# A Mamba and mixture-of-experts layer on one core: variances combined on GpSimd, the router's bias as a fifth product, and a new table of places

## Chip, cores and metric

The kernel runs on one core of a Trainium2 chip. The metric is the device time of one execution in microseconds (us), lower is better. PE is TensorE, DVE is VectorE, ACT is ScalarE, POOL is GpSimd, SP is SyncE, whose queue issues most of the DMAs.

## What is computed

The reference, cut to what matters here. The input is 8 sequences of 1024 tokens with 512 features, all in fp32; there are 16 states per feature, 4 convolution taps and 8 experts, of which each token uses two.

```python
def _layernorm(x):
    m = jnp.mean(x, axis=-1, keepdims=True); v = jnp.var(x, axis=-1, keepdims=True)
    return (x - m) / jnp.sqrt(v + 1e-5)

def mamba(x):                                   # on _layernorm(x)
    x_ssm, z = jnp.split(x @ in_proj_w.T, 2)
    x_conv = _silu(causal_conv(x_ssm, conv_w) + conv_b)
    Bm, Cm, delta = split(x_conv @ x_proj_w.T); delta = softplus(delta)
    h = exp(delta * A) * h + delta * Bm * x_conv        # for each token in turn
    y = sum_n(h * Cm) + D_param * x_conv
    return (y * _silu(z)) @ out_proj_w.T

def moe(tokens):                                # on _layernorm(x)
    logits = tokens @ router_w.T + router_b
    top_p, top_i = top_k(softmax(logits), 2)
    w = top_p / (sum(top_p) + EPS)
    return sum_k(w[k] * (tokens @ expert_w[top_i[k]]))

x = x + mamba(_layernorm(x)); x = x + moe(_layernorm(x))
```

## The kernel before

The tokens are cut into 16 blocks of 512, two to a sequence. A block's iteration consists of 64 places; at each place stands the scan of one state n (of 16) over one group c of 128 features (of 4), so place = 4n + c. For a scan ACT makes the decay (an exponential into a PSUM bank, line 930), POOL makes the product u of x and the state's row of B (line 785; one instruction serves the scans of two places and stands at every even place), and DVE runs the scan (line 1069). PE transposes the scanned states (h_T, line 1255), and DVE (for the first state ACT) adds them, weighted by C, to acc (h_sum, line 1077).

Between the scans stand the side steps of three neighbours in the pipeline. For the block whose scan has just ended: load_res (the residual x, SP), y_T (PE, line 1317), y_skip (DVE, line 1126), y_gate (POOL, line 809), out_project and out_project_end (PE, two halves of a product, lines 1240 and 1244), residual with the statistics of the second norm (DVE, lines 1134 to 1139), rstd2 (POOL), norm2 (ACT), norm2_T (PE), router (PE, line 1235), gate_logits (DVE, lines 1144 to 1148), gate_top, gate_weights, rank, row_of, weigh, scatter. For the block that is scanned next: load_x, norm_stat (DVE, lines 1085 and 1088), norm_rstd (POOL, lines 769 to 775), norm_apply (ACT), norm_T, project, the convolution, silu, z_project and the steps of delta and B. For older blocks: the tiles of the experts (rows_load on SP, rows_T and the two halves expert and expert_end on PE, with evictions on ACT and rows_store on SP) and the combination (fetch and store on SP, gather on POOL, line 885). Of the tiles of two blocks, 23, the 12 first come in an odd iteration and 11 in the next even one; the twelfth has places of 64 and more, which reach into the even block. In odd blocks from the third on DVE also makes the table of a new group of experts (new_group, from line 1194, place 6).

The order is written out by hand: tables (COMBINE, POST, PREP, EXPERTS and others for the last blocks) give each side step a place with a fraction. Every engine goes through the same list of steps and runs those that are its own, in this order, so the tables fix the order on each engine and on SP's queue, but not the times; these follow from semaphores. Within a place the scan's own steps come first, then the side steps by their fraction. load_b, which fetches a state's row of B into b_ring (two rows), stands on SP at every fourth place for the state that follows.

The steps around the change: norm_stat runs bn_stats, which leaves count, mean and sum of squares of the even and of the odd elements, and then bn_aggr, which combines them to mean and variance. norm_rstd takes two tiles of 128 tokens at a time: it adds epsilon, raises to the power −0.5, negates the mean and multiplies. The second norm has the same two steps. gate_logits adds the bias to the router's product, which frees the PSUM bank, then finds the eight largest logits and their places. The eight PSUM banks are shared by decays, h_T and the side products; a decay or product waits until the bank that it was given is free.

## Time and profile before

| what | value |
| --- | --- |
| three runs | median 2778.48 us (2769.5 to 2797.36) |
| the profiled execution | 2768.58 us, span 2766.5 us |
| PE busy | 2313.6 us (84%) |
| DVE busy | 2273.5 us (82%) |
| POOL busy | 1809.8 us (65%) |
| ACT busy | 1488.8 us (54%) |
| chain that ended last | PE 33%, DVE 24%, POOL 15%, issue 14%, ACT 11%, DMA 2% |

The span runs from the first to the last instruction of the profiled execution; its own time is 2.1 us longer. The shares are means over a prologue of some 60 us, sixteen blocks of 136 to 168 us, and a tail of some 203 us without scans. The chain of waits follows the work that ended last back through what released it; its shares say on which engines that path ran, not how busy they were.

### The profile page before, as it was taken

Reading aid. Unit: us, or ns where it says so; the run is one execution under the profiler, and the core shown is the slowest. Engines: PE = TensorE matmul, PEld = TensorE weight load, DVE = VectorE, ACT = ScalarE, POOL = GpSimd, SP = SyncE. Lnnn points to the kernel's source line nnn. Section 1 sums busy time; section 2 is a strip of 40 time slices with the busy share of each in tenths; the row PEclk is TensorE's granted clock in tenths of the full one; section 3 lists DMA queues with packets and bytes.
Section 4 is the critical chain, followed back from the end, with each engine's and each line's share of the span. In section 5 each row is a group of like instructions: output and inputs, shape, how many; then the busy total and the mean of one; then the engine's idle time right before and its main releaser. Section 6 shows DMA issues by size and latency. Waiting matters only on the chain.

```text
span 2766.5 us, 34600 instructions
## 1 busy us (share of the span) xinstructions
PE 2313.6 (84%) x9510; PEld 1336.4 (48%) x9510; DVE 2273.5 (82%) x3144; ACT 1488.8 (54%) x2417; POOL 1809.8 (65%) x1418
## 2 busy tenths in 40 slices
PE   5668777798979889798988889798987989798886
PEld 2435353554545454454545455454544545454432
DVE  3899999899899989898999979898899989888200
ACT  3554646465654746565564656556574656545221
POOL 2556767557576767768676766767686676669442
PEclk8878788799989999898999989899999999999998
DMA  3873412324233434435343444534444353456875
GB/s 121 277 264 95 155 59 58 96 77 134 73 122 112 138 118 116 132 111 145 114 146 103 123 132 109 145 104 148 115 121 128 105 155 107 126 153 183 217 209 152
DMA packets 192570, 366.27 MB, mean 132 GB/s; under 512 B 22912, under 2 KB 22912, under 8 KB 192384
## 3 DMA queue, kind: packets, MB, share of 16 engines
q1 hardware_dynamic: 144272, 263.26, 29.8%
q0 software_dynamic: 28672, 67.13, 11.3%
q10 hardware_dynamic: 19440, 33.69, 3.4%
q8 instruction: 83, 1.36, 0.2%
q14 instruction: 103, 0.84, 0.1%
HBM read 212.73 MB, written 151.26 MB: 132 GB/s over the span
## 4 chain that ended last, share of the span: by engine, by line
PE 33%; DVE 24%; POOL 15%; issue 14%; ACT 11%; DMA 2%; SPq 0%; DVEq 0%; POOLq 0%; another core or an unknown queue 0%; ACTq 0%
DVE h L1069 13%; PE bank L1240 12%; PE bank L1244 11%; POOL u L785 9%; PE bank L1255 7%; DVE acc L1077 6%; ACT bank L930 4%; PE bank L1235 3%; DVE xc L1100 2%; ACT L930 1%; ACT xc L982 1%; POOL row_scratch L872 1%; PE bank L1317 1%; POOL row_scratch L870 1%; POOL x_out L885 1%
## 5 line engine op out<-in xcount | busy, mean ns | idle before, releaser
L785 POOL TENSOR_TENSOR u<-xc,b_ring 128x1024 f32<-128x1024 f32 x512 | 1230.2, 2419 | 644.4 <-DVE h L1069 434.9
L930 ACT ACTIVATE bank<-dt,neg_a 128x512 f32<-128x512 f32 x1024 | 701.6, 689 | 799.4 <-DVE h L1069 686.4
L1255 PE MATMUL bank<-ident,h 128*128 128x128 f32 x4096 | 643.4, 292 | 240.5 <-DVE h L1069 137.5
L1255 PEld LDWEIGHTS bank<-ident,h 128*128 128x128 f32 x4096 | 511.2, 150 | 559.4 <-DVE h L1069 206.2
L1069 DVE TENSOR_TENSOR_SCAN h<-bank,h_last,u 128x512 f32<-128x512 f32 x512 | 652.7, 1276 | 93.8 <-ACT bank L930 52.6
L1077 DVE SCALAR_TENSOR_TENSOR acc<-bank,ct,acc 128x512 f32<-128x512 f32 x960 | 696.5, 726 | 7.7 <-PE bank L1255 7.5
L1069 DVE TENSOR_TENSOR_SCAN h<-bank,u 128x512 f32<-128x512 f32 x512 | 620.9, 1215 | 92.8 <-ACT bank L930 54.6
L1240 PE MATMUL bank<-w_exp,xeT 128*128 x764 | 381.6, 623 | 43.5 <-ACT xeT L1038 20.5
L1244 PE MATMUL bank<-w_exp,xeT 128*128 x764 | 362.1, 596 | 0.0
L1240 PE MATMUL bank<-xnT,w_in 128*128 128x512 f32 x512 | 257.4, 627 | 9.2 <-DVE acc L1077 3.6
L1244 PE MATMUL bank<-xnT,w_in 128*128 128x512 f32 x512 | 242.3, 596 | 0.0
L1240 PEld LDWEIGHTS bank<-w_exp,xeT 128*128 128x128 f32 x764 | 134.0, 194 | 173.8 <-issue 173.8
L1244 PEld LDWEIGHTS bank<-w_exp,xeT 128*128 128x128 f32 x764 | 136.7, 192 | 127.1 <-issue 127.1
L1100 DVE SCALAR_TENSOR_TENSOR xc<-bank,w_conv,xc 128x511 f32<-128x511 f32 (+2 forms) x192 | 140.8, 740 | 19.1 <-ACT edge L968 17.7
L885 POOL DMA_INDIRECT x_out<-result_scratch,rows_of x88 | 143.5, 1630 | 16.0 <-issue 11.7
L1038 ACT ACTIVATE xeT<-bank 128x512 f32<-128x512 f32 x191 | 111.3, 584 | 51.0 <-PE bank L1255 45.5
L1240 PEld LDWEIGHTS bank<-xnT,w_in 128*128 128x128 f32 x512 | 93.1, 200 | 92.9 <-issue 77.0
L1240 PE MATMUL bank<-w_out,sz 128*128 128x512 f32 x256 | 132.6, 644 | 1.2 <-DVE acc L1077 0.9
L1255 PE MATMUL bank<-ident,xe 128*128 128x128 f32 x660 | 106.4, 286 | 27.3 <-DMA xe<-row_scratch 26.6
L1244 PEld LDWEIGHTS bank<-xnT,w_in 128*128 128x128 f32 x512 | 90.9, 192 | 79.4 <-issue 79.4
L1045 ACT ACTIVATE ye<-bank 128x512 f32<-128x512 f32 x165 | 96.2, 583 | 47.1 <-PE bank L1244 43.9
L1244 PE MATMUL bank<-w_out,sz 128*128 128x512 f32 x256 | 120.4, 592 | 0.0
(149 smaller groups left out, 2193.1 us busy)
## 6 DMA issues: line engine op xcount, KB each, us to landing
b_ring<-b_scratch SPq DMA_DIRECT2D x256, 256.0 KB
xe<-row_scratch SPq DMA_DIRECT2D x165, 256.0 KB
result_scratch<-ye SPq DMA_DIRECT2D x165, 256.0 KB
row_scratch<-x_out ACTq DMA_DIRECT2D x32, 1024.0 KB, 5.4
x<-in_x SPq DMA_DIRECT2D x66, 256.0 KB, 4.3
x_scratch<-x SPq DMA_DIRECT2D x64, 256.0 KB, 2.4
xn<-in_x SPq DMA_DIRECT2D x62, 256.0 KB, 3.7
x_out<-x_scratch SPq DMA_DIRECT2D x44, 256.0 KB, 4.6
```

The source lines that it names most:

```text
L785: nc.gpsimd.tensor_tensor(out=u[:, at:at + 2, :], in0=xc[:, half, 2 * k:2 * k + 2, :], in1=b_ring[:, n % ROWS:n % ROWS + 1, :].to_broadcas ...
L885: nc.gpsimd.indirect_dma_start(x_out[:, q % 2, :], None, res_dram[g % 3][:, :], bass.IndirectOffsetOnAxis(ap=rows_of[g % 3][:, pos * Q + q ...
L930: nc.scalar.activation(decay_bank(j, n, c)[:], dt[:, half, :], ACT.Exp, scale=neg_a[:, c, n:n + 1]).then_inc(decay_ready, 1)
L1038: nc.scalar.activation(xeT[:, tile % 2], ps[:].rearrange("p (k t) -> p k t", k=C), ACT.Copy).then_inc(free, 1)
L1045: nc.scalar.activation(ye_of(tile), ps[:], ACT.Copy).then_inc(free, 1)
L1069: nc.vector.tensor_tensor_scan(out=h[:, n % 2, c, :], data0=decay_bank(j, n, c)[:], data1=u[:, g % UR, :], initial=first, op0=ALU.mult, op ...
L1077: nc.vector.scalar_tensor_tensor(out=acc[:, q, :], in0=hT_bank(k)[:], scalar=ct[:, ip, q, m:m + 1], in1=acc[:, q, :], op0=ALU.mult, op1=AL ...
L1100: nc.vector.scalar_tensor_tensor(out=xc[:, 1 - half, c, away:T], in0=ps[:, 0:T - away], scalar=w_conv[:, c, EDGE - away:TAPS - away], in1= ...
L1235: last = nc.tensor.matmul(ps, left(k), right(k), start=(k == 0), stop=(k == C - 1))
L1240: nc.tensor.matmul(ps, left(k), right(k), start=(k == 0), stop=False)
L1244: last = nc.tensor.matmul(ps, left(k), right(k), start=False, stop=(k == C - 1))
L1255: last = nc.tensor.transpose(ps[:, k * P:(k + 1) * P], tile(k), ident[:])
```

## The change

Three edits. The aggregation on DVE goes: bn_stats is the only instruction left in each statistic, and POOL combines the even and the odd half of the elements itself, in nine operations instead of four. The router's bias becomes a fifth product of one row into the same bank, and DVE looks for the largest logits and their places in PSUM directly; the bank is free after the second of these. And the tables get new numbers; nearly all of them differ, most by less than two places.

The core of the diff (norm 2 is changed in the same way as norm 1; of the tables only the rows spoken of below stand here):

```diff
     COMBINE = {
-        "gather": [8.8, 12.29, 29.08, 31.46, 41.89, 47.71, 54.7, 60.67],
+        "gather": [15.46, 18.52, 31.63, 33.77, 40.96, 46.13, 55.24, 59.7],
     POST = {
-        "y_T": [4.43, 4.52, 4.87, 4.87],
-        "y_skip": [5.75, 5.85, 7.57, 7.79],
-        "y_gate": [6.67, 6.71, 10.4, 10.55],
-        "out_project": [10.75, 11.89, 14.71, 15.84],
+        "y_T": [4.87, 4.87, 4.93, 4.96],
+        "y_skip": [5.67, 6.6, 7.25, 8.34],
+        "y_gate": [8.48, 9.55, 10, 11.25],
+        "out_project": [10.88, 11.89, 13.76, 14.86],
-        "residual": [12.98, 15.77, 16.24, 18.77],
-        "rstd2": [19.16, 21.93],
-        "store_x1": [9.29, 13.61, 17.19, 19.53],
+        "residual": [13.99, 15.62, 17.84, 18.58],
+        "rstd2": [19.03, 23.93],
+        "store_x1": [12.63, 14.46, 18.86, 22.03],
     PREP = {
-        "load_x": [0, 0.96, 8, 8.36],
-        "norm_stat": [5.92, 7.34, 15.35, 15.62],
-        "norm_rstd": [10.21, 19.08],
-        "norm_apply": [10.01, 10.14, 18.01, 18.99],
+        "load_x": [0, 0, 8, 13.83],
+        "norm_stat": [5.91, 5.94, 14.28, 16.79],
+        "norm_rstd": [8.04, 19.39],
+        "norm_apply": [7.44, 10.95, 19.29, 19.46],
     EXPERTS = {
-        "rows_load": [6.06, 7.2, 8.67, 20.56, 28.6, 34.67, 38.35, 39.62, 47.1, 50.39, 60.45, 62.19],
-        "expert_end": [14.16, 16.45, 20.89, 28.62, 33.06, 35.44, 42.33, 49.08, 56.19, 60.91, 62.38, 68.25],
+        "rows_load": [7.36, 8.98, 13.24, 27.58, 29.01, 33.06, 38.35, 39.62, 46.8, 50.96, 59.71, 62.19],
+        "expert_end": [13.63, 16.58, 21.53, 30.96, 33.06, 35.44, 41.39, 50.08, 56.19, 60.91, 62.38, 69.06],
     POST_END = {
-        "end_load_res": [0.7, 7.69, 8.52, 9.85],
+        "end_load_res": [0.3, 5.1, 7.42, 10.02],
...
-                        nc.gpsimd.tensor_scalar(veps[:, two, :], mv[:, two, 1:2], LN_EPS, None, ALU.add).then_inc(veps_ready, 1)
-                        pool.wait_ge(veps_ready, p * 2 + k + 1)
-                        nc.gpsimd.tensor_tensor(out=rstd[:, two], in0=veps[:, two, 0], in1=minus_half[:], op=ALU.pow).then_inc(rstd_ready, 1)
-                        nc.gpsimd.tensor_scalar(mean[:, two], mv[:, two, 0], -1.0, None, ALU.mult).then_inc(mean_ready, 1)
+                        nc.gpsimd.tensor_tensor(out=stat_sum[:, two, :], in0=stat[:, two, 1:3], in1=stat[:, two, 4:6], op=ALU.add).then_inc(stat_step, 1)
+                        nc.gpsimd.tensor_tensor(out=gap[:, two], in0=stat[:, two, 1], in1=stat[:, two, 4], op=ALU.subtract).then_inc(stat_step, 1)
+                        pool.wait_ge(stat_step, base + 1)
+                        nc.gpsimd.tensor_scalar(veps[:, two], stat_sum[:, two, 1], 4.0 / D, 4.0 * LN_EPS, ALU.mult, ALU.add).then_inc(stat_step, 1)
+                        pool.wait_ge(stat_step, base + 2)
+                        nc.gpsimd.tensor_tensor(out=gap[:, two], in0=gap[:, two], in1=gap[:, two], op=ALU.mult).then_inc(stat_step, 1)
+                        nc.gpsimd.tensor_scalar(mean[:, two], stat_sum[:, two, 0], -1.0, None, ALU.mult).then_inc(mean_ready, 1)
+                        pool.wait_ge(stat_step, base + 4)
+                        nc.gpsimd.tensor_tensor(out=veps[:, two], in0=veps[:, two], in1=gap[:, two], op=ALU.add).then_inc(stat_step, 1)
+                        pool.wait_ge(stat_step, base + 5)
+                        nc.gpsimd.tensor_tensor(out=root[:, two], in0=veps[:, two], in1=minus_half[:], op=ALU.pow).then_inc(rstd_ready, 1)
                         pool.wait_ge(rstd_ready, p * 2 + k + 1)
                         pool.wait_ge(mean_ready, p * 2 + k + 1)
-                        nc.gpsimd.tensor_tensor(out=shift1[:, two], in0=mean[:, two], in1=rstd[:, two], op=ALU.mult).then_inc(shift_ready, 1)
+                        nc.gpsimd.tensor_scalar(rstd[:, two], root[:, two], 2.0, None, ALU.mult)
+                        nc.gpsimd.tensor_tensor(out=shift1[:, two], in0=mean[:, two], in1=root[:, two], op=ALU.mult).then_inc(shift_ready, 1)
...
-                        nc.vector.bn_stats(out=stat[:, q, :], in_=xn_of(p, q)).then_inc(stat_half, 1)
-                        dve.wait_ge(stat_half, p * Q + q + 1)
                         wait(dve, shift_ready, p * 2 + q // 2 - 1)
-                        nc.vector.bn_aggr(out=mv[:, q, :], in_=stat[:, q, :]).then_inc(stat_ready, 1)
+                        nc.vector.bn_stats(out=stat[:, q, :], in_=xn_of(p, q)).then_inc(stat_ready, 1)
...
-                        nc.vector.tensor_tensor(out=logit[:, q, :], in0=ps[:, 0:E], in1=b_router[:], op=ALU.add).then_inc(free, 1)
-                        wait_used(dve, j, ("router", q))
-                        nc.vector.max(top_logit[:, q, :], logit[:, q, :]).then_inc(gate_step, 1)
-                        dve.wait_ge(gate_step, base + 1)
-                        nc.vector.max_index(top_at[:, q, :], top_logit[:, q, :], logit[:, q, :]).then_inc(gate_step, 1)
+                        nc.vector.max(top_logit[:, q, :], ps[:, 0:E]).then_inc(gate_step, 1)
+                        dve.wait_ge(gate_step, r * GATE_STEPS + q + 1)
+                        nc.vector.max_index(top_at[:, q, :], top_logit[:, q, :], ps[:, 0:E]).then_inc(free, 1)
...
-                        product(ps[:, 0:E], lambda k: xn2T[:, k, :], lambda k: w_router[:, k, :]).then_inc(full, 1)
+                        for k in range(C):
+                            nc.tensor.matmul(ps[:, 0:E], xn2T[:, k, :], w_router[:, k, :], start=(k == 0), stop=False)
+                        nc.tensor.matmul(ps[:, 0:E], ones[0:1, 0:1].to_broadcast([1, P]), b_router[0:1, :], start=False, stop=True).then_inc(full, 1)
```

## Rows read from the trace of the kernel before

**Rows 1.** Windows by block: 2, 8 and 9; the first row names the columns.
```profile
core 0: us, PE busy (x) PEld busy (x) DVE busy (x) ACT busy (x) POOL busy (x), PEclk, DMA share, GB/s
341.50:486.70 145.20, 108.00 (x456) 65.44 (x455) 136.84 (x190) 79.79 (x133) 100.55 (x83) 0.83 0.22 69
1279.30:1439.30 160.00, 143.17 (x599) 83.35 (x598) 139.02 (x190) 92.54 (x156) 113.95 (x91) 0.94 0.44 125
1439.30:1598.80 159.50, 136.80 (x583) 79.68 (x581) 145.62 (x203) 92.09 (x146) 112.47 (x86) 0.95 0.43 124
```

**Rows 2.** Windows again: block 8 cut in four stretches, same columns.
```profile
1279.30:1305.60 26.30, 16.87 (x77) 11.73 (x76) 21.77 (x27) 10.74 (x20) 17.79 (x13) 0.71 0.46 138
1305.60:1345.40 39.80, 39.78 (x164) 24.12 (x165) 32.62 (x50) 19.69 (x34) 24.88 (x23) 0.93 0.43 120
1345.40:1380.10 34.70, 33.46 (x148) 19.67 (x147) 32.86 (x51) 18.18 (x34) 22.55 (x28) 1.00 0.34 93
1380.10:1439.30 59.20, 53.05 (x213) 27.84 (x212) 51.77 (x63) 43.93 (x70) 48.73 (x30) 1.00 0.49 141
```

**Rows 3.** Chain of waits, first stretch of block 8: start us, us, what.
```profile
1290.78 1.72 PE bank L1244 x4
1292.50 0.45 PE bank L1317 x4
1305.62 2.80 PE bank L1255 x12
1308.41 2.99 PE bank L1240 x4
```

**Rows 4.** Timeline of POOL, same stretch: start us, us, what, [idle before <-releaser].
```profile
1293.86 2.50 POOL L809 TENSOR_TENSOR sz<-xc,sz 128x512 f32<-128x512 f32 x2 [5.58 <-DVEq L1129]
1298.83 1.61 POOL L885 DMA_INDIRECT x_out<-result_scratch,rows_of  x1 [0.16 <-issue]
1302.91 0.24 POOL L769 TENSOR_SCALAR veps<-mv 128x2 f32<-128x2 f32 x1
1304.43 0.19 POOL L775 TENSOR_TENSOR shift<-mean,rstd 128x2 f32<-128x2 f32 x1
```

**Rows 5.** Timeline of DVE, first stretches of blocks 8 and 9.
```profile
1294.76 0.69 DVE L1085 BATCH_NORM_STATS2 stat<-xn 128x6 f32<-128x512 f32 x1
...
1454.30 1.29 DVE L1194 TENSOR_SCALAR tiles_i<-fill 128x8 int32<-128x8 int32 x1
1471.34 1.28 DVE L1069 TENSOR_TENSOR_SCAN h<-bank,h_last,u 128x512 f32<-128x512 f32 x1 [1.91 <-issue]
```

**Rows 6.** Timeline of POOL, first stretch of block 9, and of block 8 later.
```profile
1464.22 2.50 POOL L809 TENSOR_TENSOR sz<-xc,sz 128x512 f32<-128x512 f32 x2
...
1321.26 4.67 POOL L785 TENSOR_TENSOR u<-xc,b_ring 128x1024 f32<-128x1024 f32 x2 [7.61 <-DMA b_ring<-b_scratch]
```

**Rows 7.** Groups: what, count, total busy us, mean ns, idle before (us).
```profile
L785 POOL TENSOR_TENSOR u<-xc,b_ring 128x1024 f32<-128x1024 f32 x512 | 1230.2, 2419 | 644.4 <-DVE h L1069 434.9 <-DMA b_ring<-b_scratch 204.2 <-ACT x L1008 3.5
L849 POOL TENSOR_TENSOR both<-top_prob 128x4 f32<-128x4 f32 x16 | 3.2, 200 | 1.3
L1139 DVE BATCH_NORM_AGGREGATE mv<-stat 128x2 f32<-128x6 f32 x64 | 11.7, 182 | 2.2
L1144 DVE TENSOR_TENSOR logit<-bank,b_router 128x8 f32<-128x8 f32 x64 | 10.0, 156 | 27.7 <-PE bank L1235 27.6
L1148 DVE FIND_INDEX8 top_at<-top_logit,logit 128x8 uint32<-128x8 f32 x64 | 10.2, 159 | 0.0
```

**Rows 8.** Waits: who <- whom: total us, times, longest us.
```profile
ACT bank L930 <- DVE logit L1144: 56.5, 24, 2.7
DVE h L1069 <- POOL u L785: 42.5, 41, 9.8
```

**Rows 9.** Timeline of PE in block 8: one router product.
```profile
1343.70 0.96 PE L1235 MATMUL bank<-w_router,xn2T 128*128 128x8 f32 x8
```

**Rows 10.** The page's DMA issues: count, KB each, median us to landing.
```profile
xn<-in_x SPq DMA_DIRECT2D x62, 256.0 KB, 3.7
```

More of the change, by code:

```diff
@@ new lines, in mamba_moe_kernel @@
+        "out_project_end": [11.03, 13.69, 14.86, 16.37],
+        "residual": [13.99, 15.62, 17.84, 18.58],
+        "rstd2": [19.03, 23.93],
+        "store_x1": [12.63, 14.46, 18.86, 22.03],
+        "norm2": [17.48, 19.36, 24.33, 25.3],
+        "norm2_T": [17.38, 19.67, 24.76, 24.81],
+        "norm2_evict": [19.66, 22.19, 26.29, 27.85],
+        "router": [18.68, 22.04, 26.38, 26.79],
+        "gate_logits": [20.52, 23.95, 26.79, 31.99],
+        "gate_top": [34.98],
+        "gate_exp": [36.69],
@@ L117, in mamba_moe_kernel @@
+        "dt_exp": [43.78],
+        "xp_project": [39.18],
+        "xp_evict": [41.91],
+        "c_T": [40.73],
+        "c_evict": [42.8],
+        "dt_plus": [43.88],
+        "b_scale": [43.95],
+        "b_store": [55.5],
     }
     EXPERTS = {
[L119 to L121 removed]
@@ L386, in mamba_moe_kernel @@
         stat = sb("stat", [P, Q, 6])
-        mv = sb("mv", [P, Q, 2])
-        veps = sb("veps", [P, Q, 1])
+        stat_sum = sb("stat_sum", [P, Q, 2])
+        gap = sb("gap", [P, Q])
+        root = sb("root", [P, Q])
+        veps = sb("veps", [P, Q])
         rstd = sb("rstd", [P, Q])
@@ L815, in steps_of @@
                         wait(pool, xn2_ready, (r - 1) * Q + 2 * k + 2)
-                        nc.gpsimd.tensor_scalar(veps2[:, two, :], mv2[:, two, 1:2], LN_EPS, None, ALU.add).then_inc(veps2_ready, 1)
-                        pool.wait_ge(veps2_ready, r * 2 + k + 1)
-                        nc.gpsimd.tensor_tensor(out=rstd2[:, two], in0=veps2[:, two, 0], in1=minus_half[:], op=ALU.pow).then_inc(rstd2_ready, 1)
-                        nc.gpsimd.tensor_scalar(mean2[:, two], mv2[:, two, 0], -1.0, None, ALU.mult).then_inc(mean2_ready, 1)
+                        base = (r * 2 + k) * STAT_STEPS
@@ new lines, in steps_of @@
+                        nc.gpsimd.tensor_tensor(out=stat2_sum[:, two, :], in0=stat2[:, two, 1:3], in1=stat2[:, two, 4:6], op=ALU.add).then_inc(stat2_step, 1)
+                        nc.gpsimd.tensor_tensor(out=gap2[:, two], in0=stat2[:, two, 1], in1=stat2[:, two, 4], op=ALU.subtract).then_inc(stat2_step, 1)
+                        pool.wait_ge(stat2_step, base + 1)
+                        nc.gpsimd.tensor_scalar(veps2[:, two], stat2_sum[:, two, 1], 4.0 / D, 4.0 * LN_EPS, ALU.mult, ALU.add).then_inc(stat2_step, 1)
@@ new lines, in steps_of @@
+                        pool.wait_ge(stat2_step, base + 2)
+                        nc.gpsimd.tensor_tensor(out=gap2[:, two], in0=gap2[:, two], in1=gap2[:, two], op=ALU.mult).then_inc(stat2_step, 1)
+                        nc.gpsimd.tensor_scalar(mean2[:, two], stat2_sum[:, two, 0], -1.0, None, ALU.mult).then_inc(mean2_ready, 1)
+                        pool.wait_ge(stat2_step, base + 4)
+                        nc.gpsimd.tensor_tensor(out=veps2[:, two], in0=veps2[:, two], in1=gap2[:, two], op=ALU.add).then_inc(stat2_step, 1)
@@ L820, in steps_of @@
+                        pool.wait_ge(stat2_step, base + 5)
+                        nc.gpsimd.tensor_tensor(out=root2[:, two], in0=veps2[:, two], in1=minus_half[:], op=ALU.pow).then_inc(rstd2_ready, 1)
                         pool.wait_ge(rstd2_ready, r * 2 + k + 1)
                         pool.wait_ge(mean2_ready, r * 2 + k + 1)
-                        nc.gpsimd.tensor_tensor(out=shift2[:, two], in0=mean2[:, two], in1=rstd2[:, two], op=ALU.mult).then_inc(shift2_ready, 1)
+                        nc.gpsimd.tensor_scalar(rstd2[:, two], root2[:, two], 2.0, None, ALU.mult)
@@ L823, in steps_of @@
+                        nc.gpsimd.tensor_tensor(out=shift2[:, two], in0=mean2[:, two], in1=root2[:, two], op=ALU.mult).then_inc(shift2_ready, 1)
                     elif s[0] == "gate_weights":
```

181 lines of the change are left out of this document (82 added, 99 removed).

## The prediction

> **What bounds the kernel now.** The windows come first, one for each block of 512 tokens [rows 1]. A block with experts takes 160 us, and neither VectorE nor TensorE fills it: in block 8 DVE is busy 139.0 and PE 143.2 of 160.0 us, in block 9 145.6 and 136.8 of 159.5. Blocks 1 and 2, which have no experts, are another case: DVE is busy 136.8 of 145.2 us in block 2 (94%). So work taken from DVE shortens blocks 1 and 2 almost fully; for the other blocks one must see which stretch of the block waits for what.
>
> Block 8 in four stretches [rows 2] shows it. In the first, 26.3 us, every engine has idle time and the clock granted to PE is 0.71 on the mean, a mixture of its two levels, 1.2 and 2.4 GHz. In the second, 39.8 us, PE has no gap (39.78 busy) and DVE 7.2 us of idle. In the third, 34.7 us, DVE (32.9) and PE (33.5) are both nearly full. In the last, 59.2 us, none is full. A microsecond won in the first stretch is thus one by which PE's full stretch starts sooner; one taken from DVE in the second is worth nothing; one taken in the third counts.
>
> The chain of waits of the first stretch [rows 3] goes through single steps: an expert's second half on PE (1.72 us), the transposes y_T (from 1292.50), DVE's y_skip, POOL's y_gate, and at 1308.41 out_project, with which PE's full stretch begins. POOL's timeline [rows 4] has the serial part: POOL idles 5.58 us for y_skip, then runs y_gate 0 and 1, u, a gather (1.61), u, the variance step norm_rstd (1302.91 to 1304.62) and y_gate 2 and 3 (2.50). From 1293.86 to 1307.12 that is 13.3 us, and out_project wants all four gates.
>
> **What the change costs and gives, part by part.**
>
> *DVE gives up* 128 aggregations of 182 ns, in two groups of 64 of which one is shown, and 64 bias additions of 156 ns [rows 7]. Each had a wait of its own before or behind it, worth 2.2 us per 64, about 35 ns. A block loses 8 x 0.217 + 4 x 0.191 = 2.5 us of DVE. In blocks 1 and 2 I take 2 us each: −4. Elsewhere the aggregations lie in the first two stretches, behind PE (idle DVE 4.5 and 7.2 us [rows 2]), and count nothing by themselves; if that cover went they would be worth 1.7 us a block. Of four bias additions two fall into the third stretch: −0.4 x 13 blocks = −5.
>
> *POOL gets* nine small operations for four in each of 64 variance steps. Five more of some 0.2 us [rows 7], some of them overlapping, make the chain, 1.71 us long now [rows 4], an estimated 2.6 (bounds 2.4 and 3.0): +0.9. Where it stands in the first stretch it is in the sum below. The other three of a block stand where POOL waits for others anyway; behind POOL the next u is queued, and for u DVE waits 42.5 us in the whole span [rows 8]. Between 0 and 3 x 0.9 x 13 = 35 us I take +4, near nothing, because those waits are few (41 on 512 u).
>
> *PE gets* a fifth product per router call. Eight take 0.96 us [rows 9], so one about 0.11; 4 a block in full stretches: 0.45 x 13 = +5 (bounds +3 and +7).
>
> *The router's bank* is now free after the search for the places and not after the bias, about 0.27 us later (max and search at about 0.16 each and a load, less the addition). ScalarE's decays wait for that instruction 24 times [rows 8]: between 0 and +6.5, I take +1, since DVE also arrives 0.19 us sooner. MAX8 and the search from PSUM are not in the trace; the bias addition reads PSUM in 156 ns, like the SBUF operations near it, so I take no surcharge (bounds 0 and 0.1 us x 128 = 13, mostly covered).
>
> *Order in the first stretch* is the large term. (a) The late expert's second half goes from place 68.25 (4.25 of the next block) to 69.06, that is from ahead of y_T (4.43) to behind it (4.87): in the even blocks y_T starts 1.72 us sooner [rows 3]. (b) norm_rstd 0 goes from 10.21 to 8.04, the gates to 8.48 and later, and the first two gathers out of the stretch, to 15.46 and 18.52. POOL now makes the u of place 8 in the time in which it idled for y_skip; behind norm_rstd's wait for the statistics the four gates are queued, and behind them out_project. Counted from y_skip 0: two statistics on DVE (0.69 each [rows 5]: 1.4), chain 2.6, gates 2.5, one u 2.4 [rows 7], gates 2.5 = 11.4 against 13.3: −1.9. (c) The normalised x is ready before the gates, so its transposes on PE, which now stand from 1305.62 to 1308.41 just ahead of out_project [rows 3], fit into PE's idle time: out_project follows the last gate, 1307.12, at once: −1.3. Even blocks together: −4.9.
>
> Odd blocks have no late expert, and there the table of a new group sits on DVE, from 1454.30 [rows 5] for an estimated 4.3 us (1.29 and fourteen steps at an aggregation's 0.18 with its wait of 0.035 [rows 7]). y_skip 1 now stands behind it: 1454.3 + 4.3 + 0.7 (a pass like that of a statistic) = 1459.3, then gate 1 (1.25), u (2.4), gates 2 and 3 (2.5): 1465.5, against 1466.7 [rows 6]: −1.2; with the transposes out of the way at about half their price of the even blocks, −1.8. What is late next there is the fourth u: DVE's scan waits 1.91 us at 1471.34 [rows 5]. On SP the row load of place 7.2, which waits for PE, goes to 8.98, behind load_b of place 8, and store_x1 0 from 9.29 to 12.63, behind load_b of place 12; the 7.61 us for which POOL waits for b_ring at 1321.26 [rows 6] should go too. DVE did not run short of u at that place, so I count nothing for it.
>
> Six even and six odd blocks, 3 to 14: 6 x (4.9 + 1.8) = 40 us. How much is kept? All of it, if nothing new is late in the stretches behind; nothing, if the third stretch, where DVE has 1.8 us to spare [rows 2], or the last one takes it back. I take two thirds, because PE and DVE can both follow (DVE has 7.2 us of idle in the second stretch) but nearly every other step was moved too: −27.
>
> The table's first instruction, on 8 elements, took 1.29 us [rows 5], where an aggregation takes 0.18. The Trainium skill ("SBUF — State Buffer", section "Who interferes with whom") says that a VectorE tensor_scalar in a two-port mode and a GpSimd operation lock each other out for a whole instruction; POOL's u of place 8 ran just then, and by that rule the new order, with u gone by then, would give up to 1.1 us more in each of six odd blocks, a total some 6 us lower. The sum leaves it out.
>
> Prologue and tail: the longer chain stands bare once in the prologue and twice in the tail (+0.9 each), and the tail's second load of x is asked for ahead of one store and one row load; I take +1 (−4 to +6).
>
> Sum: −4 −5 +4 +5 +1 −27 +1 = −25 us. Against the profiled execution, 2768.6 us with a span of 2766.5, that gives 2744; against the median of the three runs shown, 2778.5, it gives 2753. The two scales differ by 10 us for the same kernel; I forecast **2750**.
>
> **Rivals.** *All of it is kept.* Both full engines follow and the late loads of b_ring go: −40 −4 −5 +5 = −44: 2725 on the profile's scale, 2734 on the median's; with POOL's chain at nothing, the fifth product at +3 and the tail at −4 some 10 less. For it: PE's gapless second stretch [rows 2] simply moves. Against it: DVE's 1.8 us of slack in the third.
>
> *Given back.* The 40 us are won before out_project and lost again in the last stretch, where no engine is full and ScalarE's and POOL's orders decide; what stays is −9 +10: 2768 to 2780, no change. For it: nearly every table was changed, at places behind the first stretch too.
>
> *Slower: the fourth tile of x comes late.* load_x 3 moves from 8.36 to 13.83 on SP, behind store_x1 0 (12.63), which waits for residual 0 (13.99); norm_stat 3 stands at 16.79 on DVE. Between lie 2.8 places of 160/64 = 2.5 us, 7 us; the load needs 3.7 us [rows 10] and the issues ahead of it some 2: a margin of about 1 us. Beyond it DVE stops in its full part, and scans are queued behind. At 4 us a block, 13 times, it costs 52, and the balance is +27: 2780 to 2805. It decides from 2 us a block. Against it: the load needs only the transposes of the tile before, which now come sooner.
>
> **How the numbers follow.** Forecast (−15 to −36 us): 0.34. All kept: 0.27. Given back: 0.24. Late load or a like stall: 0.15. About 1% (28 us) is what a measurement here can tell from no change. Of the forecast's 0.34 about 0.13 lies beyond it (28 to 36 of 15 to 36), with all kept: faster 0.40; the other 0.21 and given back: same 0.45; the late load: slower 0.15. The range reaches from all kept with the low bounds, 2715, into the late load, 2796, and leaves about 0.1 out on either side; the forecast's own is 2735 to 2764.
>
> **What would show it.** Right: in an even block y_T comes ahead of the expert's second half, POOL's u of place 8 falls into the wait for y_skip, out_project starts about 24 us after the block's first scan instead of 29 (1308.4 less 1279.3), and the first stretch has a clock above 0.71; PE's waits for the normalised x shrink. The chain of nine takes 2.6 us; eight routers' products become ten in 1.2 us. Wrong: DVE waits for loads of x at norm_stat (late load); the first stretch is shorter but the last longer than 59 us (given back); u waited for more than 42.5 us by DVE (POOL's chain is dearer than I took).

## The result, and the profile after

The changed kernel takes 2796.0 us (median; 2791.8 to 2800.5) against 2769.4 for the kernel before in the same runs: a ratio of 1.0092, interval 1.0079 to 1.0105, so 25.5 us slower. The forecast was 25 us faster. The interval leaves out 1, so the kernel is slower, by a little less than the 1% that the prediction took for the smallest change that a measurement here can tell. The time lies at the very top of its range (2715 to 2796), and the sign is wrong. The profiled execution has a span of 2794.3 us against 2766.5.

Windows of the kernel after for blocks 2, 8 and 9, columns as in [rows 1]:

```profile
345.10:488.70 143.60, 109.80 (x463) 68.98 (x463) 138.31 (x178) 80.17 (x133) 103.61 (x103) 0.81 0.21 69
1298.40:1457.10 158.70, 141.18 (x605) 81.71 (x604) 139.30 (x179) 93.10 (x156) 116.95 (x111) 0.97 0.43 126
1457.10:1619.00 161.90, 137.87 (x591) 82.00 (x590) 145.66 (x190) 92.69 (x146) 115.61 (x106) 0.95 0.43 122
```

Block 8 is 1.3 us shorter, block 9 2.4 us longer. DVE, from which 2.5 us of operations a block were taken, is as busy as before (139.3 and 145.7, in [rows 1] 139.0 and 145.6). That is the first line to ask about.

The first stretch of block 8 went as the prediction has it. Timeline of PE, kernel after (start us, us, what, idle before):

```profile
1307.50 1.94 PE L1331 MATMUL bank<-ident,acc 128*128 128x128 f32 x16
1310.30 0.66 PE L1269 MATMUL bank<-ident,h 128*128 128x128 f32 x4 [0.86 <-ACT acc L959]
1310.79 1.88 PE L1258 MATMUL bank<-w_exp,xeT 128*128 x4
...
1322.26 2.77 PE L1254 MATMUL bank<-w_out,sz 128*128 128x512 f32 x3
```

y_T (1307.50) stands ahead of the expert's second half (1310.79), and out_project starts 23.9 us after the block's first scan (1298.40), against 29.1 in [rows 3]. The clock granted over these 23.9 us is 0.95, its higher level in most of them; it was 0.71 over the 26.3 us of [rows 2]. But the block as a whole gains 1.3 us, not 5. Two windows of the last stretch, from the scan of place 48 to the end of block 8, before and after, show a part of what was given back:

```profile
1406.73:1439.33 32.60, 29.92 (x118) 16.25 (x119) 29.08 (x33) 24.01 (x40) 29.17 (x18) 1.00 0.53 162
```
```profile
1422.62:1457.08 34.46, 30.22 (x121) 16.45 (x120) 29.49 (x33) 24.70 (x41) 28.20 (x17) 1.00 0.53 160
```

The clock is the same and the work nearly so, but the stretch is 1.9 us longer.

DVE's own groups in the kernel after follow (line, what, count, total busy us, mean ns, idle before), and below them, from the kernel before, the group that changed most:

```profile
L1191 DVE TENSOR_TENSOR picked_row<-pick,rank_row 128x32 f32<-128x32 f32 x32 | 41.6, 1337 | 0.5
...
L1159 DVE MAX8 top_logit<-bank 128x8 f32<-128x8 f32 x64 | 10.8, 168 | 74.0 <-PE bank L1353 74.0
L1161 DVE FIND_INDEX8 top_at<-top_logit,bank 128x8 uint32<-128x8 f32 x64 | 10.6, 165 | 0.0
L1208 DVE TENSOR_SCALAR tiles_i<-fill 128x8 int32<-128x8 int32 x9 | 4.7, 524 | 0.0
...
L1209 DVE CAST tiles_f<-tiles_i 128x8 f32<-128x8 int32 x9 | 3.5, 386 | 0.3
```
```profile
L1177 DVE TENSOR_TENSOR picked_row<-pick,rank_row 128x32 f32<-128x32 f32 x32 | 4.8, 190 | 0.5
```

An operation that the change doesn't touch, the product of the picks with the ranks (two a block, step row_of), went from 190 to 1337 ns on the mean: 36.8 us more of DVE. The mean mixes two kinds, read from the single instructions: 19 of the 32 took 1975 to 2392 ns, the other 13 took 177 to 192. The step moved from place 38.98 to 39.96, and there it begins while a u runs on POOL. Timelines of DVE and POOL in block 8 of the kernel after:

```profile
1401.60 2.01 DVE L1191 TENSOR_TENSOR picked_row<-pick,rank_row 128x32 f32<-128x32 f32 x1
```
```profile
1401.22 2.35 POOL L796 TENSOR_TENSOR u<-xc,b_ring 128x1024 f32<-128x1024 f32 x1
```

The product ends at 1403.61, u at 1403.57: it lasts as long as u does. All 19 long ones end within 0.05 us of the end of a u. In the kernel before, those that meet a u at all begin in its last 0.2 us. MAX8 and the search read PSUM without a surcharge (168 and 165 ns; the search took 159 in [rows 7]).

Waits of the kernel after (who <- whom: total us, times, longest us), of DVE:

```profile
DVE h L1089 <- ACT bank L950: 80.2, 107, 3.5
DVE top_logit L1159 <- PE bank L1353: 74.0, 32, 17.1
DVE x L1152 <- PE bank L1258: 48.2, 21, 10.9
DVE h L1089 <- POOL u L796: 38.6, 29, 9.6
```

DVE waits less for u than in [rows 8] (42.5), so POOL's longer chain is not the loss, and 74.0 us for the router's product where 27.7 us stand in [rows 7]. This wait is large, but by itself it is hardly a price: the run last_stretch_back below has 75.1 us of it and is within 3 us of stretch_new_operations, which has 33.8.

### The profile page after: what moved, and what is told of

The parts are those of the page before. It is cut to its first block, busy times and chain, and to the rows that moved or that the text cites. A ratio compares the mean times of both kernels' runs of the same rounds, so it can differ in the third digit from the quotient of the medians.

```text
span 2794.3 us, 34992 instructions
## 1 busy us (share of the span) xinstructions
PE 2333.7 (84%) x9638; PEld 1360.3 (49%) x9638; DVE 2285.8 (82%) x2952; ACT 1497.6 (54%) x2417; POOL 1859.1 (67%) x1738
## 4 chain that ended last, share of the span: by engine, by line
PE 38%; DVE 22%; POOL 15%; issue 13%; ACT 9%; DMA 2%; SPq 1%; DVEq 0%; POOLq 0%; ACTq 0%
PE bank L1254 13%; DVE h L1089 12%; PE bank L1258 11%; PE bank L1269 9%; POOL u L796 8%; DVE acc L1097 6%; ACT bank L950 3%; PE bank L1352 2%; POOL x_out L905 1%; PE bank L1249 1%; POOL sz L820 1%; POOL row_scratch L890 1%; PE bank L1331 1%; POOL row_scratch L892 1%; DVE xc L1118 1%
```

## The experiments

All ratios are to the kernel before, with the interval in brackets; 0.001 is 2.8 us.

**Operations or places?** Each half of the change by itself:

```
old_places:      after, with every table of places as before   (gather 8.8, ...; y_T 4.43, ...; row_of 38.98; ...)
old_operations:  before, with every table of places as after   (gather 15.46, ...; y_T 4.87, ...; row_of 39.96; ...)
```

> The new operations (nine on GpSimd, no aggregation, bias as a fifth product) with all tables of the kernel before. If the places are at fault (lock and router's wait): 2755 to 2772 us, ratio 0.995 to 1.001, picking products at 0.19 us. If the operations are at fault (a fifth product of 0.31 us and not 0.11, a longer chain on GpSimd): ratio 1.005 to 1.015.

> All operations of the kernel before with the new tables. If the places are at fault: ratio 1.005 to 1.02, and the picking products locked out as in the changed kernel. If the operations are: ratio 0.99 to 1.00.

Measured: 1.0066 [1.0046, 1.0086] and 1.0099 [1.0079, 1.0120]. Each alone costs 18 and 27 us, and both together 25.5: they don't add. At the new places the new operations cost nothing (25.5 us against 27), at the old ones 18; why is not shown. In old_operations the product picked_row takes 1325 ns too, so the long products, called the lock from here on, come with the places; in old_places it takes its 190.

**The order of the first stretch alone.** Kernel before, and of the new places only those of the first stretch:

```
-  gather 8.8, 12.29, ...          +  gather 15.46, 18.52, ...
-  y_T 4.43, 4.52, 4.87, 4.87      +  y_T 4.87, 4.87, 4.93, 4.96
-  y_gate 6.67, 6.71, 10.4, 10.55  +  y_gate 8.48, 9.55, 10, 11.25
-  norm_rstd 10.21, ...            +  norm_rstd 8.04, ...
-  expert_end ..., 68.25           +  expert_end ..., 69.06
   (and y_skip, norm_stat 0-1, norm_apply 0-1, norm_T 0-1, rows_load 0-2)
```

> The kernel before with the new places of the first stretch alone: y_T, y_skip, y_gate, the first two gathers, norm_stat 0 and 1, norm_rstd 0, norm_apply and norm_T 0 and 1, the last expert_end, the first three rows_load. The prediction's term: out_project starts 4 to 5 us sooner in even and 1 to 2 us sooner in odd blocks; two thirds kept gives -27 us, a ratio of 0.988 to 0.992. Rival (given back behind it): out_project sooner and the time unchanged, 0.997 to 1.003.

Measured: 2741.5 us, 0.9909 [0.9886, 0.9931]: 25 us faster, the term of the prediction (−27), and faster than both kernels.

**The lock.** Changed kernel; row_base is added to the ranks in the PSUM bank and the product reads the bank, so it has one operand in SBUF where it had two (the bank is free after the products and not before them):

```
-  tensor_tensor(out=rank_row, in0=ps, in1=row_base, op=add)
-  tensor_tensor(out=picked_row[k], in0=pick[k], in1=rank_row, op=mult)
+  tensor_tensor(out=ps, in0=ps, in1=row_base, op=add)
+  tensor_tensor(out=picked_row[k], in0=pick[k], in1=ps, op=mult)
```

> The changed kernel with one edit: the row bases are added in the PSUM bank itself, and the two products that pick a token's rows read it there, so that each of them has one SBUF input and not two. Theory of the lock (these two products took 190 ns each before and 1337 ns on the mean after, because GpSimd's product u was running; 36.8 us of VectorE): they fall back to about 0.19 us, and the time falls by 20 to 37 us against the changed kernel, a ratio to the kernel before of 0.996 to 1.002. Rival (VectorE then only waits longer for the router, 3 us a block, or for decays): the products get short, the time stays within 8 us of the changed kernel, ratio 1.006 to 1.012.

Measured: 1.0039 [1.0022, 1.0055]. Its group:

```profile
L1192 DVE TENSOR_TENSOR picked_row<-pick,bank 128x32 f32<-128x32 f32 x32 | 4.5, 183 | 0.6
```

The product is back at 183 ns at the same place beside the same u, and 14.7 us of the loss are gone, of 37 us of busy time: the rest did not reach the end of the kernel. The same edit, with the operations of before (old_operations):

> The operations of before at all the new places (2794.7 us, ratio 1.0099), but row_base added to the ranks in the PSUM bank, so that picked_row's products read one operand of SBUF and one of PSUM. If the stretched products (1.3 us for 0.19) are paid for in full on DVE: -37 us, ratio about 0.997. If half is hidden by waits that DVE has anyway, as with the new operations (-15 to -19): 1.003 to 1.005. If the stretch is only a symptom of DVE waiting for POOL's u in another guise: no change, 1.008 to 1.010. What is then left above 0.991 (the first stretch's places alone) is what the places behind it cost.

Measured: 1.0061 [1.0038, 1.0083], 10.5 us less than old_operations, under a third of the 36 us by which the products lengthened there. What is left above the first stretch's order alone (0.9909) is 42 us, the price of the other places with these operations.

**Which of the operations costs?** The variances on POOL alone, the fifth product alone, both at all places of before:

```
variance_on_pool:
-  DVE bn_stats, bn_aggr; POOL veps, rstd, mean, shift
+  DVE bn_stats; POOL stat_sum, gap, veps, gap, mean, veps, root, rstd, shift
fifth_product:
-  DVE tensor_tensor(out=logit, in0=ps, in1=b_router, op=add)
+  PE matmul(ps, ones[0:1, 0:1].to_broadcast([1, P]), b_router[0:1, :], start=False, stop=True)
```

> All places of before, the variances combined on POOL, the bias still added on DVE. The new operations at the old places cost +18 us together; this asks which half does. Theory A (POOL's chain of nine stands bare in the first stretch of 12 blocks and delays u elsewhere): +12 to +18 us, ratio 1.004 to 1.0065, DVE's wait for u above the 42.5 us of before and near 54. Theory B (the fifth product and the later router's bank do it): at most 4 us here, ratio within 0.9985 to 1.0015. As predicted before the result: about -4 (blocks 1 and 2) +4 (POOL's chain) +1, so nothing.

> All places and operations of before, but the router's bias as a fifth part of its product. Theory B: PE is busy 20 us longer (0.31 us of PE for each of 64 calls, by the trace of the changed kernel) and nearly all of it stands in full stretches: +12 to +18 us, ratio 1.004 to 1.0065. Theory A: at most +4 us, ratio 0.9985 to 1.0015, since DVE drops 64 additions of 156 ns. As predicted before the result: +5 -5 +1 = +1.

Measured: 0.9999 [0.9982, 1.0015] and 1.0076 [1.0053, 1.0098]. The variances cost nothing, the product 21 us. PE's timelines around one router: what follows the product of [rows 9] (1343.70) in the kernel before, and the same with the fifth product:

```profile
1344.52 0.64 PE L1255 MATMUL bank<-ident,xe 128*128 128x128 f32 x4
```
```profile
1345.76 1.03 PE L1335 MATMUL bank<-w_router,xn2T 128*128 128x8 f32 x8
1346.72 0.38 PE L1336 MATMUL bank<-b_router,ones 1*128 1x8 f32 x2
1347.04 0.66 PE L1252 MATMUL bank<-ident,h 128*128 128x128 f32 x4
```

From the first router product to the next step's start it takes 0.82 us before and 1.28 here (medians over all 64: 0.813 and 1.200). One product is two instructions (x2, as four are x8). By the medians the fifth product adds 0.387 us to this spacing. Three runs ask what in that is the price:

```
product_of_zeros:  bias added on DVE as before; PE also multiplies a row of ones by a row of zeros
bias_by_identity:
-  matmul(ps, ones[0:1, 0:1].to_broadcast([1, P]), b_router[0:1, :], ...)
+  matmul(ps, ident[:], b_router[:], ...)
bank_read_twice:   maximum and search read the bank; no fifth product, no bias
```

> All places and operations of before, the bias still added on DVE, but PE issues the same fifth product with a row of zeros, which changes no result. Theory 1 (PE's time for the product, 0.38 us from the fourth product's last start to the next instruction's, sets the end): +17 to +24 us as with the real one, ratio 1.006 to 1.0085. Theory 2 (the bank that DVE now reads in two operations comes free later): nothing here, 0.9985 to 1.0015. As predicted before the result: 0.11 x 4 x 13, so +5 us, 1.002.

> The fifth product of the router, but with the identity (128 rows) and the bias on all 128 partitions in place of a row of ones and a row of the bias; all else as before. Theory 1a (the weight load of one row does not overlap the products on either side, which have 128): the product falls from 0.38 to 2 x 0.11 = 0.22 us of PE, 8 us in 52 calls, ratio 1.0035 to 1.0055 against 1.0076. Theory 1b (a fifth product is as dear whatever its height): 1.0065 to 1.0085 again. Theory 2 (the bank): the same as 1b, and PE's busy time lower without any gain.

> All places of before; DVE takes maximum and places from the router's bank in two operations, as in the changed kernel, and there is no fifth product: the router's bias is left out, so this run does not add it anywhere. Theory 1 (TensorE's time for the product is the whole price): DVE loses 64 additions and nothing else changes, 0.997 to 1.0005. Theory 2 (the bank, free later, holds the products and decays that follow): +5 to +9 us, 1.002 to 1.0035. As predicted before the result: +1 for the bank and -5 for DVE, 0.9985.

Measured: 1.0047 [1.0032, 1.0063], 1.0028 [1.0010, 1.0045] and 0.9979 [0.9967, 0.9991]. The timeline of the identity's run:

```profile
1356.59 0.96 PE L1335 MATMUL bank<-w_router,xn2T 128*128 128x8 f32 x8
1357.40 0.37 PE L1336 MATMUL bank<-b_router,ident 128*128 128x8 f32 x2
1357.63 0.63 PE L1252 MATMUL bank<-ident,h 128*128 128x128 f32 x4
```

Here it is 1.04 us (median 1.036), so the product by 128 rows adds 0.223 where the one by a single row adds 0.387, and 13 us of the 21 are gone. bank_read_twice, which adds the bias nowhere, shows that DVE's part by itself gains 6 us and that the bank that is read twice costs nothing that shows. Between bank_read_twice and fifth_product lie 27 us for 64 x 0.387 = 24.8 us of PE; between it and bias_by_identity 13.6 us for 64 x 0.223 = 14.3. So with the additions gone from DVE, at these places, the price is PE's time for the product. One result doesn't fit: the product of zeros takes PE the same 0.387 us (median 1.200), yet with the bias on DVE it costs only 13 us, where 24.8 were to be expected. Why it is cheaper there was not found, so the rule is not shown beyond this case.

**The same in the new first stretch.** The kernel first_stretch with these operations added:

```
stretch_variance:        + the POOL part of the diff above
stretch_new_operations:  + both parts
stretch_identity:        + both parts, with  matmul(ps, ident[:], b_router[:], ...)
```

> Variances on POOL, bias on DVE as before, only the first stretch's places new. If the variances cost nothing here as at the old places (0.9999): 0.989 to 0.9925, the same as the first stretch alone (0.9909). If the shorter chain after the new order leaves the longer variance chain bare between u and the gates (0.9 us in 12 blocks): 0.994 to 0.996. If blocks 1 and 2 give their 2 us each and nothing else is lost: 0.9885 to 0.990.

> Both new operations, the places of the first stretch new, all others as before; thus the changed kernel without the places behind its first stretch (and, as picked_row does not meet u there, without the lock). If the two parts add up: -25 +18 = -7 us, ratio 0.9975. If the dearer chain is paid for only where norm_rstd stood between the gates (old places), most of the 18 goes away: -15 to -25 us, ratio 0.991 to 0.9945. A value over 1.000 would say that the new operations themselves spoil the first stretch.

> The kernel with the new operations and the new places of the first stretch alone (0.9958), but the fifth product by the identity, 1.036 us from the router's first start to the next instruction's in place of 1.200 (0.813 before). If the 13.5 us over the first stretch alone are the product: 8 to 10 us less, 0.992 to 0.9935. If they are the chain of variances under the new order or the bank: 0.995 to 0.9965 as it was. Under 0.990 would mean that DVE's 2.5 us a block are worth something in this order.

Measured: 0.9908 [0.9890, 0.9926], 0.9958 [0.9944, 0.9971] and 0.9929 [0.9911, 0.9947]. The variances are free here too; the product costs 13.9 us, of which 8 are its single row.

**What the other places cost.** From 0.9958 to pick_from_psum's 1.0039 some 22 us are left, and what differs is the other places, nearly all of them behind the first stretch, and the ranks in the bank. The first guess was the wait for the router:

```
-  rstd2 19.16, 21.93   +  rstd2 19.03, 23.93
-  router 18.97, 21.04, 25.63, 27.28       +  router 18.68, 22.04, 26.38, 26.79
-  gate_logits 20.88, 23.99, 27.75, 30.66  +  gate_logits 20.52, 23.95, 26.79, 31.99
   (and norm2, norm2_T, norm2_evict)
```

> New operations, first stretch new (0.9958), and now also the second norm and the router at their new places (rstd2, norm2, norm2_T, norm2_evict, router, gate_logits), without the lock. Theory: the search for the places of tile 2 stands only 0.41 places (1.0 us) behind its product and DVE waits for it, 3.0 us a block as with all new places: DVE's wait for the router goes from 33.8 to 70 us or more and the time by 10 to 25 us, ratio 0.9995 to 1.005. Rival (that wait takes the place of others, and the cost of the places behind the first stretch lies elsewhere): the wait appears but the ratio stays at 0.994 to 0.9975.

Measured: 1.0048 [1.0029, 1.0066], 25 us more. The number is as the theory has it, but DVE's wait is not (50.6 us, not 70). What grew is ScalarE's wait for POOL's step of the second norm, to 69.9 us from 34.4. Putting rstd2 back (19.16, 21.93) should then have helped:

> The run with new places for the second norm and the router (1.0048 against 0.9958 without them), but with rstd2 back at 19.16 and 21.93. Theory: ScalarE's norm2 2 (24.33) waits for POOL's step at 23.93, 35 us more in the span, and the decays behind it hold DVE: 12 to 25 us go, ratio 0.996 to 1.0005. Rival (DVE's wait for the router's product of tiles 1 and 2, or a PSUM bank that the last search holds for 4.9 places): 1.003 to 1.006.

Measured: 1.0163 [1.0135, 1.0191], 32 us more again. ScalarE's waits in the two runs, and POOL's in the second:

```profile
ACT x L1028 <- POOL shift L842: 69.9, 17, 10.3
```
```profile
ACT x L1028 <- POOL shift L842: 100.5, 17, 9.7
```
```profile
POOL stat_sum L828 <- DVE stat L1155: 45.7, 16, 3.1
```

That theory fell: POOL came to the step earlier and stood there for the statistics (45.7 us, 3.5 in new_router_places), and ScalarE's wait grew. And the changed kernel has only 28.8 us of ScalarE's wait, so this pair tells of tables that were moved in part, and not of the changed kernel. Where the changed kernel does lose is read from its progress: when each scan starts, counted from its block's first, less the same of the kernel before (means over blocks 3 to 14 in us, worked out from the traces; minus is earlier; the last column is the block's length; the last run, last_stretch_back, is explained below):

```
                            scan 12   24    40    48    60   end
first stretch alone   odd     -1.1  -0.5  -0.5  -0.5  -0.5  -0.5
                      even    -2.2  -3.1  -3.1  -3.2  -3.2  -3.2
+ new operations      odd     -1.1   0.1   0.0   0.1   0.1   0.1
                      even    -2.5  -1.8  -1.6  -1.6  -1.7  -1.6
pick_from_psum        odd     -0.8   0.5   0.6  -0.4   2.0   1.6
                      even    -3.8  -2.7  -2.6  -3.0  -0.5  -1.0
after                 odd     -0.8   0.4   1.4   0.4   2.9   2.4
                      even    -3.0  -1.6  -0.7  -1.3   1.2   0.8
last_stretch_back     odd     -1.1   0.4   0.6   0.0   0.0   0.2
                      even    -1.7  -2.5  -2.3  -3.0  -3.0  -3.0
```

Without the lock the changed kernel stands at scan 48 as early as the others, and then loses 2.4 us a block, odd and even, between scans 48 and 60. To the block's end 2.0 of them stay, in the changed kernel as in pick_from_psum, and 2.0 also in both runs with the operations of before at the new places (old_operations, new_places_no_lock). So this loss comes with the places, without the lock and whatever the operations. POOL and DVE in block 9 of pick_from_psum there:

```profile
1587.69 1.01 POOL L890 DMA_INDIRECT row_scratch<-x_first,row_at  x1 [0.28 <-issue]
1589.01 0.97 POOL L892 DMA_INDIRECT row_scratch<-x,row_at  x1 [0.30 <-issue]
1590.01 2.37 POOL L796 TENSOR_TENSOR u<-xc,b_ring 128x1024 f32<-128x1024 f32 x1
```
```profile
1592.47 1.28 DVE L1089 TENSOR_TENSOR_SCAN h<-bank,h_last,u 128x512 f32<-128x512 f32 x1 [1.01 <-POOL u L796]
1596.62 1.28 DVE L1089 TENSOR_TENSOR_SCAN h<-bank,h_last,u 128x512 f32<-128x512 f32 x1 [0.39 <-issue]
...
1603.89 1.28 DVE L1089 TENSOR_TENSOR_SCAN h<-bank,h_last,u 128x512 f32<-128x512 f32 x1 [1.68 <-ACT bank L950]
```

The third scatter (57.69, was 59.82) stands ahead of the u of place 58, and DVE's scan waits 1.01 us for that u. The scatters alone were put back in pick_from_psum, and then also the bias by the identity:

```
scatter_back:  -  scatter 46.94, 53.76, 57.69, 64.06   +  scatter 48.38, 52.16, 59.82, 62.85
mended:        the same, and  matmul(ps, ident[:], b_router[:], ...)
```

> The changed kernel with the ranks added in PSUM (1.0039), and only the four places of the scatter back at those of before (48.38, 52.16, 59.82, 62.85 for 46.94, 53.76, 57.69, 64.06). Theory: scatter 1 stands ahead of u 54 and scatter 2 ahead of u 58 on POOL, each 2.3 us of POOL, and DVE's scan 58 waits 1.01 us for u, scan 54 0.35, and smaller ones: a block loses 2.2 us between scans 48 and 60 in 12 to 13 blocks; so -15 to -28 us, ratio 0.994 to 0.9985. Rival (the last stretch loses them to ScalarE's decays anyway): 1.002 to 1.005.

> The changed kernel with three edits: ranks added in PSUM (the lock, 1.0092 to 1.0039 alone), scatter's places of before, and the router's bias by a product with the identity. If the causes add up: 1.0039 less 0.006 to 0.010 for the scatter less 0.003 to 0.0045 for the product, so 0.990 to 0.995. If the scatter's places are not a cause: 0.9995 to 1.001.

Measured: 1.0138 [1.0113, 1.0163], 27 us worse, and 1.0144 [1.0115, 1.0172], so the identity gives nothing in that order. The wait at that scan did go; DVE's waits in block 9 of scatter_back at the scans that follow are these:

```profile
1612.62 1.28 DVE L1089 TENSOR_TENSOR_SCAN h<-bank,h_last,u 128x512 f32<-128x512 f32 x1 [1.46 <-issue]
1621.26 1.28 DVE L1089 TENSOR_TENSOR_SCAN h<-bank,h_last,u 128x512 f32<-128x512 f32 x1 [3.04 <-ACT bank L950]
```

1.46 for 0.39, and 3.04 for 1.68: a wait was changed for two larger ones. So the scatters by themselves are not the cause. The whole group was taken back next: every step at place 46 or later in both tables, for the sixteen blocks and not for the tail:

```
-  scatter as above
-  b_store 55.5                         +  b_store 50.38
-  gather ..., 46.13, 55.24, 59.7       +  gather ..., 47.71, 54.7, 60.67
   (and weigh, store, z_project, z_evict and the experts' steps from place 46 on,
    among them expert_end 69.06 back to 68.25, which is part of the first stretch's order)
```

> The changed kernel with the ranks added in PSUM (1.0039), and every step of the blocks 0 to 14 that stands at place 46 or later in both tables back at its place of before (weigh, scatter, gather, store, b_store, z_project, z_evict, and the experts' steps there). If the order of the last stretch, where the block's progress shows 2.0 to 2.5 us lost between scans 48 and 60, is the cause: 20 us go, ratio 0.995 to 0.999. If the lateness is made earlier and only shows there: 1.002 to 1.006. If any place taken back without its neighbours costs, as with the scatters alone: over 1.008.

Measured: 0.9967 [0.9949, 0.9984], 20 us less. DVE's remaining waits in that part of block 9 (scans 52 to 62) are these two, none for u:

```profile
1576.10 1.28 DVE L1089 TENSOR_TENSOR_SCAN h<-bank,h_last,u 128x512 f32<-128x512 f32 x1 [0.41 <-ACT bank L950]
1587.56 0.75 DVE L1097 SCALAR_TENSOR_TENSOR acc<-bank,ct,acc 128x512 f32<-128x512 f32 x1 [1.01 <-PE bank L1270]
```

From scan 48 to the block's end this run takes 0.1 us more than the kernel before, where pick_from_psum takes 2.0 more (means over blocks 3 to 14): over twelve blocks that is 23 us, against 20 measured. The expert's step that went back with the group stands ahead of y_T again; the even blocks are later at scan 12 (−1.7 for −3.8) and hardly at scan 24 (−2.5 for −2.7). The loss behind the first stretch is thus shown to lie in the order of the last stretch as a whole. Which of its steps must stand together is open.

**The account**, each kernel the one above with one thing changed:

| kernel | ratio to before | step, us |
|---|---|---|
| first stretch's places | 0.9909 | −25 |
| + variances on POOL | 0.9908 | 0 |
| + fifth product, by the identity | 0.9929 | +6 |
| the same by a single row | 0.9958 | +8 |
| + new places of the second and third stretch, prologue and tail | 0.9967 | +2 |
| + new places of the last stretch (pick_from_psum) | 1.0039 | +20 |
| + product of picks and ranks from SBUF: the changed kernel | 1.0092 | +15 |

The shares are those of this order of the steps. The fifth row has the ranks in the bank and the late expert's step at its old place besides, so its step of 2 us and the next one of 20 hold only roughly. And the operations' 14 us are not there at the end of the list: with all new places the operations of before are no faster than the new ones (1.0099 against 1.0092, and without the lock 1.0061 against 1.0039). The lock is 10.5 us with those of before.

## Why the prediction was right or wrong, point by point

The step that failed is the one that covered all places behind the first stretch by keeping two thirds of the gain. It put at nothing what those places cost by themselves, and they cost 35 us by the account above. The term of the fifth product was too small besides. The first stretch itself gave what was forecast, in part by luck.

- **Order of the first stretch (−27): the mechanism right, 25 measured, but the size by luck.** What was won was kept whole, not by two thirds: the even blocks end 3.2 us earlier and hold that from scan 24 to the end. The gain itself was put too high, at 40 us, where the twelve blocks are 22 us ahead at scan 24, and the two errors nearly cancel. I measured the stretch in block 8, where out_project starts 29.1 us after the first scan; over the six even blocks it is 24.7 to 29.6, mean 27.4, and with the new order 24.4. So the 4.9 us were 2.9 on the mean. In the odd blocks out_project doesn't start sooner at all (28.3 in block 9 before, 28.5 with the order alone). There the gates do end 0.9 us sooner, but out_project follows the last of them by 2.0 us where it was 0.9, and PE's wait just before it is put down to DVE's h_sum. The odd blocks end 0.5 us earlier, where 1.8 was forecast. One block is not a sample of six.
- **The fifth product (+5): mis-sized, 13 to 27 measured.** The wrong step is "eight take 0.96 us [rows 9], so one about 0.11". x8 are four products of two instructions each, so even by that row one product costs 0.24; I wrote myself that eight would become ten. Measured, the product by a single row adds 0.387 us and one by 128 rows 0.223. The 1.2 us that I forecast for the ten, where the eight last 0.96, are 1.34 in fifth_product (1345.76 to 1347.10), and the sum didn't use them. It has a slip as well: 0.45 x 13 is 5.9, not 5.
- **POOL's chain (+4), blocks 1 and 2 (−4): right as a sum, 0 measured.** The chain of nine takes 2.42 us in block 8 (1311.16 to 1313.58; estimated 2.6, bounds 2.4 and 3.0). DVE's wait for u is 49.2 us in variance_on_pool (42.5 before) and 38.6 in the changed kernel. Blocks 1 and 2 gave 0.8 and 1.3 us in variance_on_pool (144.9 to 144.2, 145.2 to 143.9), not 2 each; in the changed kernel block 1 is 1.6 us longer and block 2 1.5 shorter.
- **Bias additions (−5) and the router's bank (+1): right in size.** bank_read_twice has both and gained 6 us. That the gain lies in the third stretch, as the term says, is not shown: the profiled execution of that run is only 0.8 us shorter than that of the kernel before. There is no surcharge for PSUM, as taken.
- **"Nearly every other step was moved too": the step that failed.** I covered all other places by keeping two thirds, as if the most they could do were to take back the gain. They cost 35 us by the account: 20 in the last stretch and 15 by the lock. The rival "given back" names the right place, the last stretch, where ScalarE's and POOL's orders decide, and what went there, 20 of 25 us, is most of the gain, as the rival has it. The windows of block 8 show it: 34.5 us for 32.6. By itself this rival ends at no change; only with the product and the lock, which it does not have, is the kernel slower.
- **The lock.** The prediction names contention between DVE and POOL, but takes up only the rule for two-port modes, for one instruction, the table's first, which was slow in the trace of before. What cost time was the case of two SBUF operands (the last section quotes the rule). It should have been asked of every such DVE operation that moved: row_of goes from 38.98 to 39.96, and its products then begin while a u runs. Nor did the new order give much where I thought, 1.1 us in each of six blocks: tiles_i fell from 820 to 524 ns on the mean, but the cast behind it rose from 171 to 386 (two of its nine took over 1.1 us), 0.7 us less in all nine groups together.
- **The late fourth tile of x: did not happen.** DVE waits 3.8 us in the whole span for loaded tiles at the statistics of the first norm, where it waited 3.4 before.

The forecast of −25 and the result of +25.5 are 51 us apart: the lock 15, the last stretch 20, and the operations 14 where my terms for them make 1 in all, by the account and so in its order of steps; the 3 us that remain are within the intervals.

## What to carry to other kernels

When a step moves in a hand-made order, check every instruction in it against what will run beside it on the other engines, not only the waits: here an operation of 0.19 us that meets one of 2.4 us on POOL cost 15 us, more than the 6 us that were measured for work taken from DVE. Price an added product by the start of the next instruction, not by a share of a busy time; here the same product by 128 rows was cheaper than by one row (8 us). A table of places is one object: putting the four scatters back to where they were good cost 27 us, putting back the whole stretch gave 20. And the price of a part depends on what the others do: the same operations cost 18 us at the old places and nothing at the new ones.

## What the runs showed of the hardware

- A DVE product of two SBUF operands, 128x32, takes 190 ns in the kernel before. Where it begins while a u of POOL (2.4 us) runs, it lasts to the end of that u or of the next: 1975 to 2392 ns, 19 of 32 in the changed kernel. With one operand in PSUM it takes 183 ns beside the same u. The Trainium skill ("SBUF — State Buffer", section "Who interferes with whom") says that a VectorE instruction with two SBUF inputs contends with a GpSimd instruction that reads SBUF; the traces agree.
- A router's fifth product, two fp32 instructions, adds 0.387 us to PE's spacing when it has one row of weights, and 0.223 when it has 128 (medians over 64). The Trainium skill ("TensorE: Matmul & The Clock Gate", section "LDWEIGHTS (loading the stationary operand)") says that the time of a weight load goes by its columns and not by its rows. The loads themselves agree (0.29 us for two of one row in fifth_product, 0.30 for two of 128 in bias_by_identity); the difference in spacing does not follow from them. It states elsewhere ("TensorEngine Tiling (Array Packing)", section "Key Properties") that a change of the tiling mode drains the engine; that would give such gaps, and the runs, which tried only 1 and 128 rows, do not show it to be the cause.
